# Group-norm statistics by pairs of batches, two down-weight pieces loaded early, and eight expert-weight pieces in the first pass

**Trace summary.** The page is one execution under the profiler, slowest core; times in us unless marked ns, Lnnn a source line. Parts: engine busy times, 40 slices in busy tenths (PEclk is TensorE's granted clock), DMA queues, the critical chain, the costliest instruction groups (busy, mean ns, idle before and its releaser), DMA issues.

```text
span 574.9 us, 12745 instructions
## 1 busy us (share of the span) xinstructions
PE 511.1 (89%) x3347; PEld 451.1 (78%) x3347; DVE 377.2 (66%) x994; ACT 280.4 (49%) x682; POOL 295.4 (51%) x315
## 2 busy tenths in 40 slices
PE   3878997879999994297999999999999999999992
PEld 2655687746767773177999999999999999999982
DVE  4674744449999996954666666666666666666661
ACT  5786121247777763004545555455554545555450
POOL 1024601137767772832566565665656656566632
PEclk9999999769999998569999999999999999999998
DMA  7972445545555540112455545455445555545532
GB/s 245 298 233 74 123 150 168 187 129 171 180 174 181 179 133 19 10 34 67 97 94 103 94 90 101 90 103 94 90 99 94 103 93 98 94 91 103 94 47 27
DMA packets 55196, 66.83 MB, mean 116 GB/s; under 512 B 10380, under 2 KB 49296, under 8 KB 55128
## 3 DMA queue, kind: packets, MB, share of 16 engines
q0 software_dynamic: 16528, 29.82, 27.0%
q1 hardware_dynamic: 33784, 31.61, 18.0%
q10 hardware_dynamic: 4832, 4.72, 2.6%
HBM read 44.08 MB, written 22.17 MB: 115 GB/s over the span
## 4 chain that ended last, share of the span: by engine, by line
DMA 38%; PE 26%; issue 13%; DVE 9%; POOL 5%; ACT 3%; SPq 2%; POOLq 2%; ACTq 0%; DVEq 0%
DMA out<-y,dest 32%; PE ps L819 4%; POOL out L1463 4%; PE ps L838 3%; PE ps L821 3%; PE ps L820 3%; PE ps L671 3%; DMA stage_g<-in_wg 3%; PE ps L803 2%; PE ps L736 1%; DMA x_more<-in_x 1%; PE ps L885 1%; POOLq L1456 1%; DVE in_row L1230 1%; PE ps L752 1%
## 5 line engine op out<-in xcount | busy, mean ns | idle before, releaser
L1463 POOL DMA_INDIRECT out<-y,dest x71 | 112.7, 1588 | 46.8 <-DMA out<-y,dest 27.9
L1450 POOL DMA_INDIRECT rows<-h_rows,token x71 | 70.5, 992 | 93.9 <-ACT gate L647 83.6
L819 PE MATMUL ps<-wg_hi,h_hi 128*128 x284 | 89.6, 315 | 1.1 <-DVE h_lo L1261 1.1
L819 PE MATMUL ps<-wd_hi,act_hi 128*128 x284 | 85.5, 301 | 1.6 <-DVE act_lo L1277 1.5
L821 PE MATMUL ps<-wg_hi,h_lo 128*128 x284 | 83.7, 295 | 0.0
L820 PE MATMUL ps<-wg_lo,h_hi 128*128 x284 | 83.5, 294 | 0.0
L820 PE MATMUL ps<-wd_lo,act_hi 128*128 x284 | 79.6, 280 | 0.0
L821 PE MATMUL ps<-wd_hi,act_lo 128*128 x284 | 79.5, 280 | 0.0
L636 ACT ACTIVATE silu<-ps 128x512 f32<-128x512 f32 x71 | 42.5, 599 | 61.9 <-PE ps L909 61.8
L654 ACT ACTIVATE gt<-ps 128x128 fp32r<-128x128 f32 x71 | 19.7, 278 | 83.0 <-PE ps L671 83.0
L1277 DVE TENSOR_TENSOR act_lo<-ps,act_hi 128x512 fp32r<-128x512 f32 x71 | 49.1, 692 | 14.3 <-ACT act_hi L659 14.3
(11 more groups left out here) (237 smaller groups left out, 1215.3 us busy)
## 6 DMA issues: line engine op xcount, KB each, us to landing
stage_g<-in_wg SPq DMA_DIRECT2D x32, 208.0 KB, 3.8
xbuf<-in_x SPq DMA_DIRECT2D x48, 128.0 KB, 2.6
h_rows<-gb_bc ACTq DMA_DIRECT2D x4, 1024.0 KB, 6.9
stage_d<-in_wd SPq DMA_DIRECT2D x32, 128.0 KB, 2.1
out<-x2buf SPq DMA_DIRECT2D x32, 128.0 KB, 1.9
h_rows<-h SPq DMA_DIRECT2D x32, 128.0 KB, 1.9
x_more<-in_x SPq DMA_DIRECT2D x16, 128.0 KB, 4.4
rows<-h_rows,token POOLq DMA_INDIRECT x71, 3.4
```

The costliest lines, as they stand in the source:

```text
L819: pe.matmul(out_, hi, w_hi, start=first, stop=False)
L1450: pool.indirect_dma_start(rows[:, s % ROWBUFS, :], None, h2_dram, bass.IndirectOffsetOnAxis(ap=token[:, s:s + 1], axis=0))\
L1463: pool.indirect_dma_start(out, bass.IndirectOffsetOnAxis(ap=dest[:, s:s + 1], axis=0), y[:, s % YBUFS, :], None, compute_op=ALU.add).then_ ...
```

**Old kernel.**

- median of three runs: 575.73 us (575.12 to 579.96)
- the profiled execution: 576.6 us, span in the trace 574.9 us
- mean granted TensorE clock: 0.954
- TensorE matmul busy: 511.1 us (89%)
- VectorE busy: 377.2 us (66%)
- ScalarE busy: 280.4 us (49%)
- GpSimd busy: 295.4 us (51%)
- first pass: about 0 to 49 us
- attention products: about 51 to 117.5 us
- second pass: about 117.5 to 229 us
- routing and experts: the rest

**Reference program.**

```python
def _L0_attn_ref(x, Wqkv_w, Wqkv_b, gn_w, gn_b, out_w, out_b):   # 32 heads of 8
    qkv = x @ Wqkv_w.T + Wqkv_b
    ...
    a = jnp.einsum('bthd,bshd->bhts', q, k)
    ctx = jnp.einsum('bhts,bshd->bthd', a, v)
    g = ctx.transpose(0, 2, 3, 1)
    mean = g.mean(axis=(2, 3), keepdims=True)
    var = ((g - mean) ** 2).mean(axis=(2, 3), keepdims=True)
    gh = (g - mean) * jax.lax.rsqrt(var + EPS)
    gh = gh * gn_w.reshape(H, Dh, 1) + gn_b.reshape(H, Dh, 1)
    ctx = gh.transpose(0, 3, 1, 2).reshape(B, S, Dm)
    return ctx @ out_w.T + out_b

def _L0_ffn_ref(hidden_states, W_A, W_B, W_up, W_down):          # 8 experts, top 2, rank 64, width 512
    gate_hidden = jnp.einsum('nh,erh->ner', x, W_A)
    scores = jnp.sqrt(jnp.sum(gate_hidden * gate_hidden, axis=-1))
    topk_scores, topk_idx = jax.lax.top_k(scores, K)
    ...
    g = jnp.einsum('ner,efr->nef', gate_hidden, W_B)
    up = jnp.einsum('nh,efh->nef', x, W_up)
    y = jnp.einsum('nef,ehf->neh', jax.nn.silu(g) * up, W_down)
    ...

mod = (_silu(L0_c) @ L0_wmod)          # six rows per batch: sa, ca, ga, sb, cb, gb
h = _layernorm(x) * (1 + ca) + sa
x = x + ga * _L0_attn_ref(h, ...)
h = _layernorm(x) * (1 + cb) + sb
x = x + gb * _L0_ffn_ref(h, ...)
```

**Modification.** Three things change. In the first pass every fourth tile brings a piece of `wg` in place of every second, so 8 pieces stand there, and 3 in place of 2 stand at each of the eight later places (12 beside the first products, 12 beside the moments); the loops of the first pass are written out for all four batches. The products, moments and statistics of the attention are reordered, with statistics and head means for batches 0 and 1 first and then for 2 and 3, each with operations on half as many columns; the transfers that fill the gate rows are issued after the last split in place of before it. In the second pass the pieces 2 and 3 of the down weights are loaded into a part of `wd_lo` that is written only at the end, so that they need not wait for a staging buffer.

```diff
-G_EVERY = 2
+G_EVERY = 4
 G_FIRST = TILES // G_EVERY
 G_LATER = (G_CHUNKS - G_FIRST) // (2 * BATCH)
...
+        def raw_down(k, have):
+
+            if have(2) and not have(4):
+                n = D_W + (k - 4) * D_CHUNK
+                return wd_lo[:, n:n + D_CHUNK].bitcast(F32), wd_early[k - 2]
+            return stage_d[:, k % 2, :], wd_in[k % 2]
...
-            token_steps(sp, first_pass, 0, 2, {
+            token_steps(sp, first_pass, 0, BATCH, {
...
                 if have(0):
-                    if have(2):
+                    if have(6):
                         sp.wait_ge(d_wlo, t - 1)
-                    sp.dma_start(stage_d[:, k % 2, :], wd[:, bass.ds(t * D_CHUNK, D_CHUNK)])\
-                      .then_inc(wd_in[k % 2], 16)
+                    elif have(4):
+                        sp.wait_ge(d_wlo, t - 3)
+                    to, done = raw_down(k, have)
+                    sp.dma_start(to, wd[:, bass.ds(t * D_CHUNK, D_CHUNK)]).then_inc(done, 16)
...
@@ ScalarE @@
+            def deviations(pair):
+                bs = slice(2 * pair, 2 * pair + 2)
+                act.wait_ge(stat_pe, 2 * pair + 2)
+                act.activation(stat[:, 5, bs, :], bank[2 * pair + 1][:, 0:2 * HC].rearrange("p (b j) -> p b j", b=2),
+                               ACT.Sqrt, bias=eps_col[:, 0:1]).then_inc(stat_std, 1)
+                act.wait_ge(stat_step, pair * STAT_SHIFT + STAT_SCALE)
+                for b in (2 * pair, 2 * pair + 1):
+                    for j in range(HC):
+                        ins = act.activation(a_cn[:, b, j, :], a_cn[:, b, j, :], ACT.Copy, scale=stat[:, 6, b, j:j + 1])
+                    ins.then_inc(att_ev["scaled"], 1)
+
+            splits(0)
+            keep_a(0)
+            keep_a(1)
+            splits(1)
+            keep_a(2)
+            columns(0)
+            splits(2)
+            keep_a(3)
+            splits(3)
             act.wait_ge(gb_in, 16)
             for b in range(2):
                 gate_rows(b)
...
+            deviations(0)
+            columns(1)
             for b in range(2, BATCH):
                 gate_rows(b)
+            deviations(1)
...
@@ TensorE @@
+            def head_means(pair, n):
+                row, step = ((1, STAT_MU), (4, STAT_SQ))[n]
+                pe.wait_ge(stat_step, pair * STAT_SHIFT + step)
+                pe.matmul(bank[2 * pair + n][:, 0:2 * HC], headavg[:],
+                          stat[:, row, 2 * pair:2 * pair + 2, :].rearrange("p b j -> p (b j)"),
                           start=True, stop=True).then_inc(stat_pe, 1)
...
+            for b in range(2):
+                outer(b)
+            for b in range(2):
+                moments(b)
+            outer(2)
+            squares(0)
+            squares(1)
+            outer(3)
+            head_means(0, 0)
+            moments(2)
+            head_means(0, 1)
+            moments(3)
+            squares(2)
+            squares(3)
+            output(0)
+            head_means(1, 0)
+            output(1)
+            head_means(1, 1)
+            output(2)
+            output(3)
...
@@ VectorE @@
+            splits(0)
+            keep_a(0)
+            keep_a(1)
+            weigh(0)
+            splits(1)
+            weigh(1)
+            keep_a(2)
+            splits(2)
+            statistics(0, 0)
+            keep_a(3)
+            splits(3)
+            statistics(0, 1)
+            weigh(2)
+            statistics(0, 2)
+            weigh(3)
+            for part in range(3):
+                statistics(1, part)
...
@@ GpSimd @@
+            for b in range(3):
+                sums(b)
+            shifts(0)
+            sums(3)
+            shifts(1)
```

More of the change, by code:

```diff
@@ L75 @@
 STAT_MU, STAT_SQ, STAT_SCALE, STAT_SHIFT = 2, 8, 10, 12
+PAIRS = BATCH // 2
 ROUTE_CONSTS = 9
@@ L297, in build @@
         wd_in = [sem(f"wd_in{i}") for i in range(2)]
+        wd_early = [sem(f"wd_early{i}") for i in range(2)]
         sb_in = sem("sb_in")
@@ L382, in token_steps @@
                     between[t]()
-            with eng.Fori(alone, BATCH) as b:
-                for k in range(TB):
-                    step(b, k, lambda n: True)
+            if alone < BATCH:
+                with eng.Fori(alone, BATCH) as b:
+                    for k in range(TB):
+                        step(b, k, lambda n: True)
             for k in range(lag):
@@ L391, in chunk_of @@
         def chunk_of(b, k):
-            return b * (TB // G_EVERY) + k // G_EVERY, k // G_EVERY % GBUFS
+            n = b * (TB // G_EVERY) + k // G_EVERY
+            return n, n % GBUFS
         def up_banks(par):
             return ps[:, 5 * par:5 * par + 2, :]
+        def raw_down(k, have):
[3 more added lines that the diff above has]
+            return stage_d[:, k % 2, :], wd_in[k % 2]
         def back(b, k, n):
@@ L525, in first_pass @@
                     n, buf = chunk_of(b, k)
-                    split_high(n, buf, b * (TB // G_EVERY // GBUFS) + k // G_EVERY // GBUFS + 1)
-            token_steps(act, first_pass, 3, 2)
+                    split_high(n, buf, n // GBUFS + 1)
+            token_steps(act, first_pass, 3, BATCH)
             act.wait_ge(mod_cols, 2)
@@ L550, in _, with splits, keep_a @@
             act.wait_ge(bkv_in, 16 * BATCH)
-            for b in range(BATCH):
+            def splits(n):
+                for n in range(G_FIRST + G_LATER * (BATCH + n), G_FIRST + G_LATER * (BATCH + n + 1)):
+                    split_high(n, n % GBUFS, n // GBUFS + 1)
+            def keep_a(b):
                 act.wait_ge(att_pe["acn"], b + 1)
@@ L554, in _, with columns @@
                    .then_inc(att_ev["acn"], 1)
+            def columns(pair):
+                for b in (2 * pair, 2 * pair + 1):
+                    act.wait_ge(att_pe["cols"], b + 1)
+                    act.activation(cols[:, b, :], bank[4 + b][:, 0:6], ACT.Copy).then_inc(att_ev["cols"], 1)
+            def deviations(pair):
[4 more added lines that the diff above has]
+                act.wait_ge(stat_step, pair * STAT_SHIFT + STAT_SCALE)
+                for b in (2 * pair, 2 * pair + 1):
+                    for j in range(HC):
[10 more added lines that the diff above has]
+            splits(3)
             act.wait_ge(gb_in, 16)
@@ L606, in second_pass @@
                         act.dma_start(cb_bc[:], mod_dram[:, 2, :].partition_broadcast(P)).then_inc(cb_in, 16)
-                    act.wait_ge(wd_in[i], 16 * (TB // 2 * b + k // 2 + 1))
-                    act.activation(wd_hi[:, bass.ds(t * D_CHUNK, D_CHUNK)], stage_d[:, i, :], ACT.Copy)\
+                    raw, done = raw_down(k, have)
+                    act.wait_ge(done, 16 if not have(4) else 16 * (TB // 2 * b + k // 2))
+                    act.activation(wd_hi[:, bass.ds(t * D_CHUNK, D_CHUNK)], raw, ACT.Copy)\
                        .then_inc(d_whi, 1)
@@ L711, in first_pass @@
                           start=(k == 0), stop=(k == TB - 1)).then_inc(gram_done, 1)
-            token_steps(pe, first_pass, 0, 2, {4: modulation_columns, 8: biases_q, 9: lambda: biases_kv(0),
+            token_steps(pe, first_pass, 0, BATCH, {4: modulation_columns, 8: biases_q, 9: lambda: biases_kv(0),
                                                11: lambda: biases_kv(1), 15: banks_free})
@@ L756, in _, with outer @@
                 ins.then_inc(att_pe["kv"], 1)
-            for b in range(BATCH):
-                pe.wait_ge(attw_in, 4 * 16)
+            def outer(b):
                 pe.wait_ge(att_ev["kv"], b + 1)
@@ L768, in _, with moments @@
                 ins.then_inc(att_pe["anc"], 1)
-            for b in range(BATCH):
+            def moments(b):
                 pe.wait_ge(att_ev["acn"], b + 1)
@@ L784, in _, with squares @@
                                   start=(m == 0), stop=(m == HC - 1))
-            for b in range(BATCH):
+            def squares(b):
                 pe.wait_ge(prod_sum, b + 1)
@@ L791, in _, with output @@
                 ins.then_inc(att_pe["cols"], 1)
-            for n, (row, step) in enumerate(((1, STAT_MU), (4, STAT_SQ))):
-                pe.wait_ge(stat_step, step)
-                pe.matmul(bank[n][:, 0:BATCH * HC], headavg[:], stat[:, row, :, :].rearrange("p b j -> p (b j)"),
+            def head_means(pair, n):
[3 more added lines that the diff above has]
+                          stat[:, row, 2 * pair:2 * pair + 2, :].rearrange("p b j -> p (b j)"),
                           start=True, stop=True).then_inc(stat_pe, 1)
-            pe.wait_ge(stat_std, 1)
-            pe.wait_ge(stat_step, STAT_SHIFT)
-            for b in range(BATCH):
+            def output(b):
+                pe.wait_ge(stat_std, b // 2 + 1)
                 pe.wait_ge(att_ev["scaled"], b + 1)
@@ L810, in _ @@
                 ins.then_inc(att_pe["c0"], 1)
+            pe.wait_ge(attw_in, 4 * 16)
+            for b in range(2):
[18 more added lines that the diff above has]
+            output(3)
             pe.wait_ge(att_ev["c0"], BATCH)
```

(57 more changed lines are left out.)

**Estimate beforehand.** The first pass was taken as bound by transfers, then ScalarE, the attention as latency-bound waits, the second pass by a down piece: 575.7 - 4.5 - 2.5 - 3.7 = 565.0 us, range 560.5 to 571.0.

**Outcome.** Run time went down by 1.4%.

The changed kernel took 568.72 us in the median (565.79 to 572.72) against 577.38 us of the kernel before in the same comparison: a ratio of 0.9858, with a 95% interval of 0.9818 to 0.9898. The profiled execution took 567.77 us, its span in the trace is 566.0 us.

The account below looks back on a forecast made before the run.

Parts of the forecast that it names:

- First pass: Start of the kernel, bound by transfers, then ScalarE: fewer expert-weight pieces there save 4.5 us together.
- the second long wait for x: First pass, x behind the weights, 6.96 us: about three pieces fewer move before it, saving some 2.3 us.
- Second pass: Start of the second pass: the third down piece, waited for 4.75 us, is loaded early; about 3.7 us go.
- Attention: Attention stage: reordering by pairs hides most of some 7 us, extra splits cost part; 2.5 us kept.
- the wait for the statistics: Attention, first statistics step to first output product, TensorE nearly still: most of 4.4 us hides behind other products.
- the slow clock: Attention, TensorE's first output product group, 3.75 us for 1.89: most of 2.7 us hides behind other products.
- four more splits in VectorE's queue: Attention, beside the moments: 0.59 us each, queued with the statistics; TensorE waits at head means and second pair's scaling.
- The rival: Attention: pieces land about 6.5 us after issue, twice, holding statistics; 13 us lost against 10.7 gained, 578 us; slower 0.04.

**Why the prediction was right, and where one of its steps was not.**

**The main cause.** The 8.9 us between the two traces come from two places: the first pass, which splits eight expert-weight pieces in place of sixteen (5.30 us), and the start of the second pass, which no longer waits for the third down piece (3.91 us). The reordered attention, the largest part of the change, gave 1.13 us net, and 1.44 us were given back behind routing. The 1.13 us are net of what eight pieces moved into the attention cost there: with the new places and the early down pieces but the old order of the attention the kernel took 573.82 us, 0.9932 of before (0.9896 to 0.9968), and with the reorder alone 574.13 us, 0.9926 (0.9887 to 0.9965), so that each of these halves gives about half of the gain. Forecast were 565.0 us from 575.73, a ratio of 0.981; measured were 568.72 from 577.38, a ratio of 0.9858 (0.9818 to 0.9898). The way and the range were right; the sum came as near as it did partly by luck, since 1.0 us more than forecast in the two passes stands against 2.8 us less in the attention and behind routing.

**First pass: forecast 4.5 us, measured 5.30.** The prediction reckoned 2.3 us up to the second long wait for x and 2 us behind it. The traces show that wait's end move from 26.63 to 23.56 us, 3.07 us, and another 2.23 us to the end of the pass; in two other kernels with eight pieces that wait ended at 24.80 and 25.28 us, so the split into two halves is rough. The whole is borne out by all runs: with eight pieces the pass ended at 45.8, 46.8, 47.3, 47.9 and 49.2 us, with sixteen at 51.1, 53.6 and 55.5 us, 6.0 us apart in the mean. Writing the loops out isn't the cause: the kernel with written-out loops and sixteen pieces had the 55.5 us.

**Second pass: forecast 3.7 us, measured 3.91.** The wait of 4.75 us for the third down piece is gone. With the two pieces back in the staging buffers and all else as changed, a wait of 4.51 us came back and the pass took 110.22 us in place of 107.10. Over all runs it took 106.9 to 108.8 us with the early pieces and 110.2 to 111.0 us without. Part of the 3.91 us is TensorE's clock. With the early pieces the pass took 106.9 and 107.1 us where the granted clock stayed at 1.00 (2.4 GHz) over the first tiles, and 108.2 to 108.8 us in the three kernels where it fell to 0.50 (1.2 GHz) there; all three kernels without the early pieces fell as well. So among kernels with the fall the early pieces are worth 1.4 to 2.8 us, and the changed kernel's trace was one of the two without it. Whether the wait for the piece itself brings the fall is not shown.

**Attention: forecast 2.5 us kept of some 7, measured 1.13.** The prediction said that the wait for the statistics and the slow clock behind it would mostly hide, less what four more splits in VectorE's queue take. Both halves are real; the gain is smaller than the some 7 us, and the cost is of the size that the prediction took off, 4.5 us. In the new order, with eight pieces beside the moments as before, the stage took 60.41 and 62.09 us in place of 66.39: the reorder is worth 4.3 to 6.0 us. With twelve pieces there it took 65.26 and 64.62 us, and in the old order 70.25 us: the extra pieces cost 2.5 to 4.9 us.

The step that failed is the slow clock. The prediction counted it, 2.7 us, among the things that hide. In the changed kernel it came back: the granted clock was 0.52 to 0.63 between 94 and 98 us and 0.57 to 0.58 between 104 and 108 us, and the stretch from the first output product to the end of the last `c0_bc` took 17.34 us, where it took 13.96 us at the full clock, with sixteen pieces in the first pass and the same order. That is 3.4 us of the 4.85 us between these two kernels; the other 1.5 us are waits ahead of it. What stood ahead of the fall was small: TensorE waited 0.75 and 0.51 us for VectorE, which had the extra splits ahead of the statistics, and 0.47 us for GpSimd just before the fall, and among its products there are many of one column. In the kernel with the changed order and twelve pieces but without the early down pieces it fell too, in the stretch from 90 to 92 us (0.65), behind waits of 0.75 and 0.52 us. In the two kernels with eight pieces there, where these waits were 0.24 to 0.25 us and none, it did not fall at this point.

That the fall depends on what TensorE does ahead of it, and doesn't come whatever is done, was shown with extra products, whose results are overwritten, put into the waits ahead of it: the clock stayed at 1.00 throughout the stage and the stage took 62.47 us. Whether it is the waits or the narrow products that count, no run separates. Put in later, behind the fall, the extra products themselves ran at the slow clock, and the stage grew to 68.03 us. Two of them took 2.05 us behind the fall, four took 1.97 us at the full clock; and with the late ones the granted clock came back to 0.94 in the stretch from 104 to 106 us, after TensorE had been busy without a gap since 94 us. The Trainium skill, "TensorE: Matmul & The Clock Gate", Part 1 (The HAM clock gate), says that the slow clock is the default state and that activity releases it; these traces agree on the release, with that 0.94, and none of them tests the default state. All this rests on one trace of each kernel.

**The rival.** The prediction's way to lose was pieces that land some 6.5 us after issue and hold the statistics. It did not come: ahead of the statistics the chain holds a piece's transfer for 2.59 us, where in the kernel before it held one for 8.14 us, and the longest of ScalarE's waits for a piece there was 1.41 us (one of 3.83 us at 71 us stood off the chain). In the two kernels with the new order and eight pieces the chain has no such wait. With the old order and twelve pieces it did come, 6.14 us for one piece, and the stage took 70.25 us; but even that kernel ended at 573.82 us, 0.9932 of before. The new order also issues the gate rows behind the last split, in place of ahead of the splits, and no run has this move alone: how much of the 4.3 to 6.0 us is due to it, and how much to the statistics by pairs, is open.

**What the sum left out.** The twenty dummy products ahead of the experts took 6.97 us in place of 5.77, and from their first start to their last end 6.0 to 7.5 us over the eight kernels' traces, in no relation to what was changed (6.00 us with sixteen pieces and early down pieces, 7.33 us with sixteen and no early ones, 6.13 us with eight and early ones); with 0.24 us in the experts this makes the 1.44 us given back. It is TensorE's clock: in both traces they began at a granted clock of 0.50, and by the stretches of 2 us it rose to 1.00 an estimated 5.2 us after their first start in the changed kernel (0.58 from 246 to 248 us) and 2.6 us after it in the kernel before (0.64 from 254 to 256 us). Why it rose later is open; one trace of each kernel can't exclude an effect of the change.

**What stays open.** The parts do not show in the whole times as they do in the stages. Keeping the clock up in the attention saved 2.8 us there; in that trace the first pass ended 1.5 us later and the second pass, where the clock now fell, took 1.3 us more, so that routing began at the same 218.1 us. Its median of 568.70 us couldn't have shown 2.8 us, 0.5% of the whole, in any case: the interval of its ratio is 0.7% wide to either side. Undoing the early pieces cost 3.1 us in its stage and 0.0007 in the ratio, far within its interval. So the worth of the early pieces, and of a clock kept up, is shown in stages of single traces and not in the whole time.

**What to carry to other kernels.**

Take work out of the stage whose wait is in the chain, and ask where it lands: four pieces moved beside a latency-bound chain cost there (2.5 to 4.9 us) much of what reordering that chain had won (4.3 to 6.0 us), because they stand in the same in-order queue. Where TensorE works in short dependent products, price a wait of half a microsecond not by its length but by the clock behind it, and look at the granted clock in stretches of 2 us before and after. A buffer that lies idle until later, as the end of `wd_lo` here, is a free staging slot that takes a transfer's latency off the start of a loop.

**What the runs showed of the hardware that was not expected.**

Waits of 0.51 to 0.75 us, with one-column products between, were followed by some 3.5 to 10 us at a granted clock of 0.5 to 0.6, and in the case of 10 us TensorE was busy without a gap all that time. A single wait of 1.86 us between full products was followed by a fall in three kernels (2.38, 2.49 and 2.88 us for the next product group) and by none in a fourth (1.97 us). The first pass, with the same code, ended anywhere between 45.8 and 49.2 us. With the fall in the attention gone, one came at the start of the second pass (0.54 between 112 and 114 us); whether the one brought the other isn't shown, but it is not enough to look at the stage that was mended.
